# Moving the output projection and the routing pieces within the steps of an attention pipeline, and a new order at its end

### What does this kernel compute?

```python
x = x + 0.5 * ffn(layernorm(x), gate_w, w1, w2)
x = x + attn(layernorm(x), Wq, Wk, Wv, Wo, head_scales, head_dirs)
x = x + 0.5 * ffn(layernorm(x), gate_w, w1, w2)
```

### What was edited?

The diff has four parts.

1. **Steps of attention, TensorE.** `project` now takes tile o = k-3 and stands between `turn_qk` and score pass 1; `r_logit` (step 0) and `r_ranks` stand there too. `sink_values` and the routing pieces get their own columns of b7 (`b7v`, `b7r`), and only the first writer of a group waits for the bank's last reader. `a_project` and `sink_product` come ahead of `a_turn`; `r_turn` goes to bank b6.
2. **Steps of attention, VectorE and ScalarE.** `add(o)` stands in the middle of the step, behind waits for all that TensorE writes to b7 in that step. `r_slot` is split: `r_own` (masking of the places, the sum of the exponentials, the limit) goes ahead of the second maxima. `means` is split into `bn_stats` and `aggregate`; three of the four statistics of step 2 and all of step 3 go ahead of the second maxima, the aggregation behind them, and `bend` behind all. On ScalarE the second half of the routing's normalising goes ahead of `out_copy`.
3. **Closing.** Another order on each engine; the logits of block 14 go to a score bank.
4. **Unused products.** `warm` with 8 in all in the old closing becomes 38 in all in the new one, in groups of 1, 2, 1, 8, 2, 8 and 16.

```diff
             # TensorE, step
+                    free = wait
+                    if has(o, TILES):
+                        project(o, b, t - 3)
+                        free = beside
                     if t == 0 and has(b, B):
-                        sink_values(b)
+                        sink_values(b, free)
+                        free = beside
+                    if t == 0 and has(b - 2, B):
+                        r_logit(b - 2 + B, b, lambda i: i - 2 + B, bank7, b7r, free=free)
+                    if t == 1 and has(b - 2, B):
+                        r_ranks(b - 2 + B, b, None, None, b7r)
                     if has(c, TILES) and tc >= SINK_FROM:
-                        sink_scores(tc, b)
-                    if t == 1 and has(b - 2, B):
-                        r_ranks(b - 2 + B, b, None, None, b7)
+                        sink_scores(tc, b, free)
                     both_scores(c, tc, k, t, 1)
...
-                    if t == 0 and has(b - 2, B):
-                        r_logit(b - 2 + B, b, lambda i: i - 2 + B, bank7, b7)
...
-                    if has(f, TILES):
-                        project(f, b, t - 2)
                     if t == 3 and has(b - 1, B):
-                        r_turn(b - 1 + B, b, lambda i: i - 1 + B, bank4, b4, (b - 1 + B) * TB)
+                        r_turn(b - 1 + B, b, lambda i: i - 1 + B, bank6, b6, (b - 1 + B) * TB)
             # TensorE, closing (new order; both_scores is first in both)
+                project(TILES - 3, B, -3)
+                turn_sums(TILES - 2)
+                pe.wait_ge(st_exp, 2 * TILES - 1)
+                r_logit(full, B, lambda i: full, bank_l, logits)
+                turn_out(TILES - 2, B, -2)
+                values(TILES - 1, TB - 1)
+                sink_product(TB - 1, B - 1)
+                project(TILES - 2, B, -2)
+                turn_sums(TILES - 1)
+                r_ranks(full, B, lambda i: full, bank_r, ranks)
+                warm(1)
+                turn_out(TILES - 1, B, -1)
+                warm(2)
+                r_turn(late[0], B, lambda i: late[0], bank_t, turned, LAST * TB, HALVES[0])
+                project(TILES - 1, B, -1)
+                warm(1)
+                r_logit(late[0], B, lambda i: late[0], bank_l, logits, HALVES[0])
+                warm(8)
                 r_ranks(late[0], B, lambda i: late[0], bank_r, ranks, HALVES[0])
-                warm(6, b5[:, :])
                 r_turn(late[1], B, lambda i: late[1], bank_t, turned, LAST * TB, HALVES[1])
-                warm(2, b5[:, :])
+                warm(2)
                 r_logit(late[1], B, lambda i: late[1], bank_l, logits, HALVES[1])
+                warm(8)
                 r_ranks(late[1], B, lambda i: late[1], bank_r, ranks, HALVES[1])
+                warm(16)
             # VectorE, step
                     if has(f, TILES):
                         output(f)
                     if t == 0 and has(b, B):
+                        dve.wait_ge(a_vs, b + 1)
+                    if t == 0 and has(b - 2, B):
+                        dve.wait_ge(r_logits, b - 2 + B + 1)
+                    if has(c, TILES) and tc >= SINK_FROM:
+                        dve.wait_ge(sink_ready, sink_tile(b, tc) + 1)
+                    if has(o, TILES):
+                        add(o)
...
                     if t == 1 and has(b - 2, B):
                         r_places(b - 2 + B)
+                        owned = r_own(b - 2 + B)
...
-                    if t == 3 and has(b + 2, B):
-                        bend(b + 2)
                     if t == 2 and has(b - 1, B):
-                        dve.wait_ge(x_added, b * TB)
                         dve.wait_ge(r_xn, (b - 1 + B) * TB)
-                        means((b - 1) * TB, stats, mv[0], veps[0], r_var)
+                        bn_stats((b - 1) * TB, stats, (0, 1, 2))
+                    if t == 3 and has(b + 4, B):
+                        dve.wait_ge(x1_in, (b + 5) * 16)
+                        bn_stats((b + 4) * TB, astats, range(TB))
                     if has(c, TILES):
                         maxima(c, tc, 1)
                         least(c, tc, b + (t + 1) // TB)
                     if t == 1 and has(b - 2, B):
-                        r_slot(b - 2 + B, (b - 2) % PAYS)
+                        r_slot(b - 2 + B, (b - 2) % PAYS, owned)
+                    if t == 2 and has(b - 1, B):
+                        dve.wait_ge(x_added, b * TB)
+                        bn_stats((b - 1) * TB, stats, (3,))
+                        aggregate(stats, mv[0], veps[0], r_var)
                     if t == 3 and has(b + 4, B):
-                        a_means(b + 4)
+                        wait(dve, a_xn, (b + 4) * TB)
+                        aggregate(astats, amv, aveps, a_var)
+                    if t == 3 and has(b + 2, B):
+                        bend(b + 2)
...
-                    if has(f, TILES):
-                        add(f)
-                if b == B - 1:
-                    r_means_half(0)
             # VectorE, closing
+                add(TILES - 3)
+                output(TILES - 2)
+                r_means_half(0)
+                r_route(LAST - 1, (B - 2) % PAYS, 0, scattered_of(B - 2)[1], logits)
                 r_shift_of(LAST, 1, HALVES[0])
-                output(TILES - 2)
-                r_place(LAST - 1, (B - 2) % PAYS, ranks)
                 add(TILES - 2)
                 output(TILES - 1)
+                r_place(LAST - 1, (B - 2) % PAYS, ranks)
                 add(TILES - 1)
                 r_means_half(1)
+                r_route(LAST, (B - 1) % PAYS, 1, scattered_of(B - 1)[1], logits, ts=HALVES[0])
+                r_shift_of(LAST + 1, 1, HALVES[1])
                 r_place(LAST, (B - 1) % PAYS, ranks, HALVES[0])
                 r_route(LAST + 1, (B - 1) % PAYS, 1, scattered_of(B - 1)[1], logits, ts=HALVES[1])
                 r_place(LAST + 1, (B - 1) % PAYS, ranks, HALVES[1])
```

More of the change, by code:

```diff
@@ L539, in _, with beside @@
             turn(b6[:, 0:E], gw[:, :], ident[0:E, 0:E]).then_inc(gw_turned, 1)
+            def beside(eng, s, value):
+                pass
             def r_turn(g, i, g_of, bank, ps, normed, ts=range(TB)):
@@ L546, in r_turn, with r_logit @@
                 last.then_inc(r_turned, 1)
-            def r_logit(g, i, g_of, bank, ps, ts=range(TB)):
+            def r_logit(g, i, g_of, bank, ps, ts=range(TB), free=lambda eng, s, value: eng.wait_ge(s, value)):
                 pe.wait_ge(r_xnT, g + 1)
-                bank.take(pe, i, r_diff, lambda i: g_of(i) + 1)
+                bank.take(pe, i, r_diff, lambda i: g_of(i) + 1, free)
                 for t in ts:
@@ L853, in closing @@
             def closing():
                 full, late = LAST - 1, (LAST, LAST + 1)
+                turned, logits, ranks = sc[1][:, 0, :], sc[0][:, 0, :], sc[0][:, 1, :]
+                bank_t, bank_l, bank_r = Bank(), Bank(), Bank()
                 both_scores(TILES, 0, TILES - 1, TB - 1, 0)
-                r_logit(full, B, lambda i: full, bank7, b7)
+                project(TILES - 3, B, -3)
                 turn_sums(TILES - 2)
+                pe.wait_ge(st_exp, 2 * TILES - 1)
+                r_logit(full, B, lambda i: full, bank_l, logits)
@@ L859, in closing @@
+                turn_out(TILES - 2, B, -2)
                 values(TILES - 1, TB - 1)
                 sink_product(TB - 1, B - 1)
-                turned, logits, ranks = sc[1][:, 0, :], sc[0][:, 0, :], sc[0][:, 1, :]
-                bank_t, bank_l, bank_r = Bank(), Bank(), Bank()
-                r_ranks(full, B, lambda i: full, bank_r, ranks)
-                turn_out(TILES - 2, B, -2)
-                r_turn(late[0], B, lambda i: late[0], bank_t, turned, LAST * TB, HALVES[0])
                 project(TILES - 2, B, -2)
@@ L1054, in step @@
                         exps(k, t, 0)
+                    if t == 3 and has(b - 1, B):
+                        normalise((b - 1) * TB, xn, rstd[0], nbias, r_xn, (2, 3))
                     if has(f, TILES):
@@ L1067, in step @@
                         normalise((b + 3) * TB, an, arstd, anbias, a_xn, (2, 3))
-                    if t == 3 and has(b - 1, B):
-                        normalise((b - 1) * TB, xn, rstd[0], nbias, r_xn, (2, 3))
                     if t == 0 and has(b - 2, B):
@@ L1122, in fresh_ranks, with bn_stats, aggregate @@
                 link(v.tensor_copy(tok_now[:, :], tab["token"]))
-            def means(n0, st, m, ve, done, ts=range(TB)):
-                some = slice(ts[0], ts[-1] + 1)
+            def bn_stats(n0, st, ts):
                 for t in ts:
                     ins = v.bn_stats(st[:, t, :], tiles(n0 + t, 1).rearrange("p a d -> p (a d)"))
-                link(ins, wait_apart)
+                mark(ins)
+            def aggregate(st, m, ve, done, ts=range(TB)):
+                some = slice(ts[0], ts[-1] + 1)
+                need(chain.value())
                 for t in ts:
@@ L1133, in means @@
```

(17 more changed lines are left out.)

48 lines of the change are left out of this document (22 added, 26 removed).

### What did one profiled run look like?

One profiled execution on the slowest core, in us unless ns is written; L12 is line 12 of the kernel. 1 busy time (PEld: TensorE's weight loads), 2 busy tenths in 40 slices (PEclk: granted clock), 3 DMA queues, 4 the chain that ended last, 5 costly groups with the idle time before them and its releaser, 6 DMA issues.

```text
span 553.6 us, 10713 instructions
## 1 busy us (share of the span) xinstructions
PE 453.6 (82%) x3092; PEld 300.8 (54%) x3092; DVE 282.6 (51%) x1521; ACT 249.7 (45%) x563; POOL 223.8 (40%) x289
## 2 busy tenths in 40 slices
PE   3465299999736899999999999998997849999990
PEld 2354167777413555656565655655564525777760
DVE  4776133344215546576867785767566443243321
ACT  4445044444314255565655566554544522444430
POOL 5586403454735323240535244351114150154555
PEclk9999999999959569999999999999999858999996
DMA  8833235555423500000000000000101012555530
GB/s 281 234 143 101 64 104 171 172 169 160 133 72 96 198 1 2 21 1 2 21 16 25 12 30 12 15 22 11 32 11 42 0 53 88 150 179 164 154 109 28
DMA packets 46494, 45.65 MB, mean 82 GB/s; under 512 B 6859, under 2 KB 35684, under 8 KB 46416
## 3 DMA queue, kind: packets, MB, share of 16 engines
q1 hardware_dynamic: 41840, 36.87, 21.9%
q0 software_dynamic: 4608, 8.22, 4.4%
HBM read 29.35 MB, written 19.17 MB: 88 GB/s over the span
## 4 chain that ended last, share of the span: by engine, by line
PE 62%; DVE 15%; DMA 7%; issue 7%; POOL 5%; ACT 3%; SPq 1%; POOLq 0%; DVEq 0%; ACTq 0%
PE sc L599 13%; PE b L609 12%; PE sc L711 9%; DVE junk L1279 7%; PE sc L704 5%; DMA slots<-pay,slot_i 4%; PE b L775 4%; PE sc L718 3%; PE b L588 2%; POOL slots L1448 2%; PE b L806 2%; PE b L623 2%; PE b L679 2%; PE b L553 2%; PE b L785 2%
## 5 line engine op out<-in xcount | busy, mean ns | idle before, releaser
L1279 DVE CUSTOM_DVE_ANT_0 junk<-sc,cht 128x256 bf16<-128x256 f32 (+1 forms) x256 | 84.8, 388 | 54.6 <-PE sc L711 54.2
L1448 POOL DMA_INDIRECT slots<-pay,slot_i x64 | 63.5, 992 | 38.3 <-issue 15.9
L1014 ACT ACTIVATE probs<-sc 128x1024 f32<-128x1024 f32 x48 | 49.2, 1025 | 61.3 <-PE sc L718 61.3
L599 PE MATMUL sc<-enT,w1s 128*128 128x320 f32 x256 | 74.0, 433 | 0.8 <-DVE enT L1238 0.4
L609 PE MATMUL b<-hT,w2s 128*128 128x320 f32 x256 | 73.8, 432 | 0.0
L949 ACT ACTIVATE hT<-sc 128x320 f32<-128x320 f32 x128 | 55.9, 438 | 39.1 <-PE sc L599 28.3
L711 PE MATMUL sc<-qkT 32*128 32x256 f32 (+1 forms) x512 | 70.0, 396 | 0.0
L718 PE MATMUL sc<-qnT,qkT 32*128 32x256 f32 x448 | 67.6, 414 | 0.0
L1468 POOL DMA_INDIRECT out<-yrow,ytok x40 | 38.9, 974 | 54.4 <-DVE yrow L1248 44.6
L1468 POOL DMA_INDIRECT x<-yrow,ytok x40 | 38.9, 972 | 54.4 <-DVE yrow L1248 44.6
L599 PEld LDWEIGHTS sc<-enT,w1s 128*128 128x128 f32 x256 | 47.5, 190 | 19.8 <-issue 1.7
(11 more groups left out here) (149 smaller groups left out, 778.3 us busy)
## 6 DMA issues: line engine op xcount, KB each, us to landing
w1s<-in_L_ffn_w SPq DMA_DIRECT2D x32, 256.0 KB, 3.1
w2s<-in_L_ffn_w SPq DMA_DIRECT2D x32, 256.0 KB, 2.8
slots<-fresh SPq DMA_DIRECT2D x16, 330.0 KB, 5.3
rows<-slots SPq DMA_DIRECT2D x16, 330.0 KB, 3.4
xall<-in_L_attn_x SPq DMA_DIRECT2D x8, 256.0 KB, 4.6
xall<-x SPq DMA_DIRECT2D x8, 256.0 KB, 2.8
out<-xall SPq DMA_DIRECT2D x8, 256.0 KB, 2.2
slots<-pay,slot_i POOLq DMA_INDIRECT x64
```

Source lines behind the costliest of these rows:

```text
L599: mm(hid[f], w1s[a][:, P * f:P * (f + 1)], enT[:, :, HALF * a:HALF * (a + 1)], start=True, stop=True).then_inc(e_hid, 1)
L1014: nc.scalar.activation(probs[t % 2][:, 2 * h:2 * h + 2].rearrange("p j b g q -> p j (b g q)"), sc[h][:], ACT.Exp).then_inc(st_exp, 1)
L1279: ins = v.tensor_tensor_reduce(junk[:, head, lo:], sc[h][:, jj, 2 * P * g + lo:2 * P * (g + 1)], table[:, lo:], scale=1.0, scalar=MASKED, ...
L1448: gp.indirect_dma_start(out=slots_d[phase], out_offset=bass.IndirectOffsetOnAxis(ap=slot_i[s][:, t:t + 1], axis=0), in_=pay[s][:, t, :], i ...
```

### How long did it take before?

| | |
|---|---|
| median of 3 runs | 553.47 us (553.12 to 554.24) |
| profiled execution | 555.55 us, of which the traced span is 553.6 us |
| TensorE busy | 453.6 us, 82% of the span |
| VectorE, ScalarE, GpSimd busy | 282.6, 249.7, 223.8 us |
| mean granted TensorE clock | 0.935 of full |

### What happened to the run time?

The edit saved 2.9% of the run time.

The changed kernel takes 538.33 us (median of 4 runs, 536.72 to 538.83); the kernel before took 553.86 us beside it (4 runs, 553.12 to 555.04). The ratio is 0.9713, 95% interval 0.9685 to 0.9740: 2.9% faster. The forecast of 539.2 us (534.5 to 546.5) holds; its terms hold less well than their sum. The profiled execution took 538.47 us with a span of 536.7 us, against 553.6 us. The two spans lie 16.9 us apart and the medians 15.5: the profiled execution of the kernel before, 555.55 us, lay above its median.

The account below looks back on a forecast made before the run. The prediction took TensorE itself to bound attention, and chains through four engines its start and the closing. Terms 10.7 + 2.5 + 1.1 = 14.3 us, taken from 553.47, gave 539.2 us, range 534.5 to 546.5.

Parts of the forecast that it names:

- Blocks of attention: Steps of attention: moved project and split r_slot shorten TensorE's gaps, together 10.7 us, bounds 8.5 to 12.5.
- ScalarE's gap: Middle of step 3 in attention: the moved pair of project shortens this gap from 0.48 to 0.26 us.
- I take a held rest of 0.15 us: gap 0.78 to about 0.30: Step 2 of attention: r_slot, still blocked once by GpSimd's rotary product, leaves 0.30 us; bounds 0.16 and 0.56.
- Start of attention: First masks come earlier once bend stands behind statistics and inverse roots: 2.5 us gained, range 1.0 to 5.5.
- my parts 1.2 + 1 + 1.4: Start of attention: 1.2 us for the sooner inverse root, up to 1 for the port race, up to 1.4 for bend(1).
- Closing: Last pass to experts: reordered engines and sooner last ranks gain 1.1 us, range -0.3 to 2.5.
- rising on the way: 0.7 us sooner: Closing, last turn to last ranks: clock starts low and rises, so the ranks come 0.7 us sooner.
- The step that put the experts at "0": Expert stretches: back-to-back matmuls the change does not touch, so a gain of 0.
- The maxima stay the bound: Rival, chance 0.15: VectorE's later maxima keep setting attention's gaps; attention gives 6 to 8 us, total 543.5 us.
- The loop through b7: Rival, chance 0.04: TensorE's masks wait for maxima behind add, which waits for TensorE's b7 writes; 15 us lost, 568 us.
- The rival of the clock: Rival, chance 0.15: clock stays high from 178 to 202 us and through the closing, 3 and 1.5 us more, 535 us.
- my marks for wrong: Signs against: new waits, clock at 0.50 mid-attention, step 2 masks waiting over 0.5 us, last ranks held over 2 us.

Follow-up runs that it names:

- project_end: Changed kernel with the projection and its add back at the end of the step, sink products ahead of the ranks: 549.06 us, ratio 0.9905.
- slot_later: Changed kernel with r_slot moved behind the output of step 2 on VectorE: 536.71 us, ratio 0.9663.
- rope_waits: Changed kernel with GpSimd's first rotary product of blocks 2 to 5 waiting for the routing's slots: 535.44 us, ratio 0.9647.
- bend_alone: Kernel before with one edit, bend behind the statistics of step 3 instead of ahead of the second maxima: 550.75 us, ratio 0.9937.
- bend_back: Changed kernel with bend back ahead of the statistics and maxima of step 3: 544.43 us, ratio 0.9815.
- no8: Changed kernel without the 8 unused products ahead of the last ranks: 536.20 us, ratio 0.9685.
- best: Changed kernel with 15 unused products ahead of the last turn, 4 ahead of the last ranks, 28 behind, and r_slot behind step 2's output: 534.11 us.
- fill_waits: Changed kernel with 15 unused products ahead of the last turn, 4 ahead of the last ranks, 28 behind; GpSimd's rotary product waits for r_slot: 532.81 us.
- logit_end: Changed kernel with only r_logit back at the end of step 0, behind the values: 538.92 us, ratio 0.9729.
- no8no16: Changed kernel without the 8 unused products ahead of the last ranks and the 16 behind them: 536.18 us, ratio 0.9670.
- fill: Changed kernel with 15 more unused products ahead of the last turn, 4 instead of 8 ahead of the last ranks, 28 instead of 16 behind: 534.40 us.

### Why was the forecast right, and where not?

The total came from three terms, 10.7 + 2.5 + 1.1 = 14.3 us. The profiled spans differ by 16.9: 11.6, 6.6 (6.77 less the 0.2 that the earlier warm products account for) and -1.45. The forecast was near by luck in part: two terms too small and a term with the wrong sign made up for each other, and 1.4 of the 16.9 us are there because the profiled execution of the kernel before took longer than its median.

**Blocks of attention, 10.7 forecast, 11.6 measured: right, with one wrong step inside.** The projection as filler of the middle gap carries it (project_end). ScalarE's gap went from 0.48 to 0.25 (0.26 forecast); the first block without a projection kept 0.82 of 1.25 us (0.95 forecast), and the gap behind it 0.16 of 0.38 (0.16 forecast). Wrong was "I take a held rest of 0.15 us: gap 0.78 to about 0.30": it is 0.70, outside my bounds of 0.16 and 0.56. I had written that the rest "can still be blocked once by the same product" and then priced a rest of 0.15. But the later `valid` meets the product at its very start and takes all of it, and `slot` and `slot_i` meet GpSimd's next two. slot_later and rope_waits, which take the meeting away, gain what I had counted and more. The Trainium skill (SBUF — State Buffer, "Who interferes with whom") says that a VectorE instruction with two SBUF inputs contends with a GpSimd instruction that reads SBUF; `valid` has two, and the trace agrees (0.99 us beside the product, 0.16 apart from it). I had read the section for the limit, a one-input instruction, and not gone through the rest of `r_slot` with it.

What made up for it: the wait ahead of `project` went whole, and TensorE's busy time fell by 1.8 us, which I had put at nothing. project_end has 2.4 us more of it than the changed kernel, so it belongs to the projection's place; why the same matmuls take less there I did not measure, and their ends are modelled.

**Start of attention, 2.5 forecast (1.0 to 5.5), 6.6 measured: right mechanism, mis-sized, and in part luck.** `bend` behind the statistics is what moves the masks (bend_alone 3.9, bend_back 4.3 us), and the won race is in the rows. The masks came 4.7 us sooner behind the first warm products (3.9 in bend_alone), where my parts 1.2 + 1 + 1.4 made 3.6 (my text says 3.8). Up to the end of the norm's shift it was 2.5 us (2.2 forecast); what lies behind it gave 2.2 us, for the 1.4 of the second bend; 0.8 of the 4.7 needs the other edits of the change, as bend_alone shows. The other mistake was to take 2.5 for a clock that might stay low until 202. It came back at 191, and from the masks to the values of tile 2 it took 17.3 us instead of 19.1: another 1.8. Nothing shows that the change earned these 1.8 us: in ten traces whose programs are the same up to there this stretch took 16.5 to 20.1 us.

**Closing, 1.1 forecast (-0.3 to 2.5), -1.45 measured: wrong.** Up to the turn it went as forecast: values 1.8 us nearer to the last pass (1.6 forecast), turn 1.6 us nearer (1.75 forecast), GpSimd late next with its three scatters. The failing step is "rising on the way: 0.7 us sooner". I had worked out 2.3 us of cost for the 8 products at the low clock, "0.5 later than now", and then did not take it; 0.42 us later is what came. They ran at the low clock to the end, 3.57 us, and from turn to last ranks it took 5.50 us instead of 3.47: +2.03. no8 gives those 2.0 us back. That the clock can rise there is in two other traces with the same closing: in project_end and slot_later the 8 products took 2.60 and 2.81 us, and the ranks came 15.4 and 15.5 us behind the values instead of 16.3. In five it did not.

The -1.45 us add up so: 0.2 gained ahead of the last pass, 0.4 lost from there to the ranks, 0.15 from the ranks to the first expert matmul, 1.1 behind it. The last lies in the first expert pair. Its 16 matmuls in the kernel before, and in the changed one with the clock there (0.73 in the last row, at 0.50 in the four microseconds ahead of it):

```profile
462.89 4.54 PE L599 MATMUL sc<-enT,w1s 128*128 128x320 f32 x16 [0.38 <-issue]
```

```profile
444.88 5.60 PE L603 MATMUL sc<-enT,w1s 128*128 128x320 f32 x16
```

```profile
446.00:448.00 2.00, 2.00 (x7) 1.35 (x6) 0.02 (x1) 1.05 (x3) 0.00 (x0) 0.73 0.00 0
```

The step that put the experts at "0" failed there. The 16 products behind the ranks are not enough to bring it about: no8 keeps them and has 4.54; best and fill_waits have one and the same closing and differ (5.87 and 4.54). Of the seven traces with the closing of the changed kernel four are long (5.34 to 5.87) and three have 4.54 or 4.55 (logit_end, slot_later, project_end). What sets it stays open, and so does whether these products have a part in it: the traces with none behind the ranks (before, bend_alone, no8no16) all have 4.54, but they are only three.

**The rivals.** "The maxima stay the bound" holds in part: they are 5.4 of the 7.7 us of waits left, but the blocks are 11.6 us shorter, not 6 to 8. The loop through b7 did not close. VectorE's new wait is there: `add` waits for the logits six times in the blocks, 4.2 us in all. But the longest is 0.7 us, within the slack of about 1 us that the prediction gave it, and TensorE waits for nothing in return. The rival of the clock came true at the start of attention only; in the closing its reverse did, unused products at the low clock that cost 2.0 us.

**The details named ahead.** Project waits 0: yes. Maxima about 3: 5.4, reached only when `r_slot` and the rotary product are kept apart (2.6 in slot_later and rope_waits). Blocks 29.5 us long: 29.8 (257.79 to 287.57). Limit under 0.2 us: 0.16. Wide masks near 187: the masks that stood at 190.05, which are 128 x 256, at 185.11; the first of 128 x 512 at 193.33. Last ranks 16.5 to 17.5 us behind the last pass: 17.9. "Masks waiting over 0.5 us in step 2" was one of my marks for wrong, and it stands; so does "the last ranks held by unused products for over 2 us", just (2.03).

### What carries over to other kernels?

Work that must be done anyway belongs in the gap whose end another engine sets: moving one pair of matmuls per step half a step gave 8 to 9.7 of 11.6 us, and the order of a small routine on VectorE at the head of a chain another 4. Where a small instruction is blocked by another engine's long one, moving it is not enough: go through each instruction that then meets the long one, or let the long one wait. Unused products that are to raise the clock belong where TensorE is idle anyway: in fill they cost nothing there and the ranks came 0.6 us sooner than in no8 (single traces). Ahead of a matmul on the chain, 8 of them at the low clock cost 2.0 us.

### What did the runs show of the chip that I had not expected?

- VectorE's instructions on 4 elements per partition can be held for all of a GpSimd rotary product (0.99 us for 0.16 in `valid`, 0.99 for 0.15 in `anbias`). GpSimd can give way at no cost here: in rope_waits its product starts 1.06 us behind the start of `r_slot` instead of 0.23, and the blocks are 2.6 us shorter.
- The granted clock at the start of attention does not follow the program's order closely. It fell to 0.50 anywhere between 176 and 185 us and came back at 191 to 202, with TensorE nearly always busy from its masks on. In after_again, the same program as the changed one, it came back about 1 us later counted from the first warm products. Where it came back at 198 or later, the values of tile 2 lie 19.1 to 20.1 us behind the masks (before, bend_alone, project_end, slot_later, best); where it was back by 194, 16.5 to 17.8 us (the nine others). Both kernels with `r_slot` behind the output of step 2 had it late, but that edit moves nothing ahead of block 2, which starts later; up to there their programs are those of eight other traces, all of which had it early. So single traces of this kernel can differ by 3 us for a reason that no edit carries, and the terms above are taken between moments of one stretch.
